# Two attention and feed-forward layers on one core: a loop over batch pairs becomes a straight list of steps, with new score, bias and expert stages

## What was changed

The loop is gone: every engine runs one straight list of steps, in which the four pairs are interleaved in a fixed order, and every buffer use has a fixed place in a table. Both layers now take maxima from scores and weights from turned scores, with 64 rows per half of the heads (six products of parts, a row for the maximum, a spare), so that two halves lie on different rows of TensorE. Layer 0's bias and mask are added by matmuls of a constant selector with bfloat16 bias windows into 32 output rows at a time. Chunks grow from four heads to eight. The split of queries and keys subtracts in the accumulator on TensorE in place of GpSimd. The split of the maxima and the normalizing go to GpSimd. The experts go in four units of two chunks; DMAs spread the router's weights, VectorE multiplies gate and up, and GpSimd the weight. The value bias is folded into the output row. Inputs of all pairs are loaded at the start.

```diff
-            with pe.Fori(1, PAIRS - 1) as i:
-                body(i)
-            body(PAIRS - 1)
...
+            scores(0, 1, 0, 0)
+            turned(0, 0, 0, 0)
+            project("Q", 0, 2)
+            scores(0, 1, 0, 1)
+            project("Q", 0, 3)
+            turn_max(0, 0, 1)
+            project("K", 1, 2)
...
+            def add_bias(dst, t, c):
+                for hh in range(2):
+                    h = HALF * hh + 4 * c
+                    for g in range(4):
+                        pe.matmul(dst[32 * g:32 * g + 32, hh], stack4, bias[t][:, g, h:h + 4],
+                                  start=True, stop=False, skip_group_check=True)
+
+            def products(dst, left, right, l, b, c):
+                tok = slice(b * SEQ, (b + 1) * SEQ)
+                for j in range(4):
+                    for hh in range(2):
+                        r = slice(64 * hh, 64 * hh + 64)
+                        ins = pe.matmul(dst[:, hh, j * SEQ:(j + 1) * SEQ], left[r, 4 * c + j, tok], right[r, 4 * c + j, tok],
+                                        start=(l == 1), stop=True, skip_group_check=True)
+                return ins
...
+            def scores(l, p, b, c):
...
+                dst = fill(pe, f"S{l}{p}{b}{c}")
+                if l == 0:
+                    add_bias(dst, "S", c)
...
+                filled(products(dst, q, k, l, b, c), f"S{l}{p}{b}{c}")
...
+            def turned(l, p, b, c):
...
+                if l == 0:
+                    add_bias(dst, "T", c)
+                if c == 0:
+                    pe.wait_ge(sem(f"max{l}{w}{b}_in"), 16 * (p // 2 + 1))
+                filled(products(dst, stacks[f"K{l}{w}"], stacks[f"Q{l}{w}"], l, b, c), f"T{l}{p}{b}{c}")
...
+            def less_part(t, n, l, p):
+                pe.wait_ge(sem(f"{t}{('top', 'mid')[n]}{l}"), p + 1)
...
+                pe.matmul(at(f"{t}{l}{p}")[:, 0:TOK], negib, parts(t, l, p)[:, n], start=False, stop=True,
+                          skip_group_check=True).then_inc(sem(f"{t}{('less', 'rest')[n]}{l}"), 1)
...
+            def context(l, p, b, c):
...
+                for hh in range(2):
+                    for j in range(4):
+                        out = dst[32 * j:32 * j + 32, 0:TOK].rearrange("p (qb a i) -> p qb a i", a=2, i=32)[:, :, hh]
+                        ins = pe.matmul(out, va[:, p % 2, b, l, 4 * hh + j, 16 * c:16 * c + 32], pt[:, hh, j],
+                                        start=(c == 0 and hh == 0), stop=(c == 1), skip_group_check=True)
...
+            def split_max(l, p, b):
...
+                pool.tensor_copy(to[:, 0], src).then_inc(sem(f"max_top{l}"), 1)
+                pool.wait_ge(sem(f"max_top{l}"), 2 * p + b + 1)
+                pool.tensor_tensor(rest, src, to[:, 0], ALU.subtract).then_inc(sem(f"max_rest{l}"), 1)
...
+            def weigh(p, u):
...
+                pool.tensor_tensor(h[:].rearrange("p (c t) -> p c t", c=2), h[:].rearrange("p (c t) -> p c t", c=2),
+                                   cbS[:, p % 2, 2 * u:2 * u + 2], ALU.mult).then_inc(sem("weighted"), 1)
...
+            def spread_weights(p):
...
+                for e in range(EXPERTS):
+                    r = 64 * (e % 2)
+                    src = combT[e:e + 1, p % 2].unsqueeze(1).broadcast_to([1, 64, TOK])
+                    sp.dma_start(cbS[r:r + 64, p % 2, e // 2], src).then_inc(sem(f"spread{p % 2}_in"), 16)
...
+            def row_max(l, p, b, c):
...
+                free(dve.tensor_reduce(mx[:, l, p % 2, b, c].rearrange("p a j -> p (a j)"),
+                                       src[:].rearrange("p a (j k) -> p (a j) k", j=4), AX.X, ALU.max), use)
...
+            load(wg[:], wg_d, "moe")
+            load(wu[:], wu_d, "moe")
+            load(wd[:], wd_d, "moe")
+            load(swd[HID:128], swd_d, "moe")
+            load(ident[:], ident_d, "ident")
+            load(consts[:].bitcast(U16), consts_d, "consts")
+            load_ctx(0)
```

More of the change, by code:

```diff
@@ L54, in sem @@
             return sems[name]
[L56 to L70, removed]
@@ L120, in fill @@
[L120 to L134, removed]
@@ new lines, in normalize @@
+            def normalize(n, p):
+                if n == 0 and p == 0:
+                    pool.wait_ge(sem("half"), 1)
+                pool.wait_ge(sem(f"variance{n}"), p + 1)
+                pool.tensor_tensor(rstd[:, p], ve[:, p], half[:], ALU.pow).then_inc(sem(f"rstd{n}"), 1)
+                pool.wait_ge(sem(f"rstd{n}"), p + 1)
+                for b in range(2):
+                    ins = pool.tensor_scalar(xn[:, p, b], xr[:, p, b], mv[:, p, b, 0:1], rstd[:, p, b:b + 1],
+                                             ALU.subtract, ALU.mult)
+                ins.then_inc(sem(f"norm{n}"), 1)
@@ new lines, in _ @@
+            normalize(3, 0)
+            router_norm(0)
+            residual(1, 2)
+            normalize(1, 2)
+            weigh(0, 0)
+            normalize(3, 1)
+            router_norm(1)
+            residual(1, 3)
+            weigh(0, 1)
+            normalize(1, 3)
+            weigh(0, 2)
+            residual(2, 2)
+            normalize(2, 2)
+            weigh(0, 3)
+            residual(2, 3)
+            weigh(1, 0)
+            normalize(2, 3)
+            weigh(1, 1)
+            weigh(1, 2)
@@ new lines, in weights @@
+            def weights(l, p, b, c):
+                use = f"T{l}{p}{b}{c}"
+                src = read(act, use)
+                old = user_before(f"p{l}{p}{b}{c}")
+                if old is not None:
+                    ol, op, ob, oc = (int(n) for n in old[1:])
+                    if oc == 0:
+                        act.wait_ge(sem(f"context{ol}"), 2 * op + ob + 1)
+                    else:
+                        read(act, f"C{ol}{op}{ob}")
+                free(act.activation(at(f"p{l}{p}{b}{c}")[:].rearrange("p a j q -> p a (j q)"), src[:], ACT.Exp), use)
@@ new lines, in _ @@
+            turned_x(0, 3)
+            turned_ctx(3)
+            value_rows(1)
+            last_part("K", 1, 1)
+            weights(0, 0, 0, 0)
+            top_part("K", 1, 2)
+            turned_max(0, 0, 1)
+            top_part("Q", 0, 2)
+            mid_part("K", 1, 2)
+            top_part("Q", 0, 3)
+            mid_part("Q", 0, 2)
+            turned_max(0, 1, 0)
+            mid_part("Q", 0, 3)
+            weights(0, 0, 0, 1)
+            last_part("K", 1, 2)
+            weights(0, 0, 1, 0)
@@ new lines, in _ @@
+            weights(0, 0, 1, 1)
+            turned_max(0, 1, 1)
+            weights(0, 1, 0, 0)
+            weights(0, 1, 0, 1)
+            top_part("K", 0, 3)
+            last_part("Q", 0, 2)
+            last_part("Q", 0, 3)
+            weights(0, 1, 1, 0)
+            weights(0, 1, 1, 1)
+            mid_part("K", 0, 3)
+            top_part("K", 1, 3)
+            last_part("K", 0, 3)
+            turned_x(1, 0)
+            gelu(0, 0)
+            mid_part("K", 1, 3)
+            turned_max(0, 2, 0)
@@ new lines, in _ @@
+            gelu(0, 1)
+            turned_x(1, 1)
+            gelu(1, 0)
+            gelu(1, 1)
+            weights(0, 2, 0, 0)
+            turned_x(2, 0)
+            weights(0, 2, 0, 1)
+            top_part("Q", 1, 0)
+            mid_part("Q", 1, 0)
+            last_part("Q", 1, 0)
+            turned_x(2, 1)
+            last_part("K", 1, 3)
+            top_part("Q", 1, 1)
+            turned_gate()
+            mid_part("Q", 1, 1)
+            last_part("Q", 1, 1)
+            turned_max(0, 2, 1)
@@ new lines, in _ @@
+            turned_max(0, 3, 0)
+            turned_max(0, 3, 1)
+            turned_max(1, 0, 0)
+            turned_max(1, 0, 1)
+            weights(1, 0, 0, 0)
+            weights(1, 0, 0, 1)
+            turned_max(1, 1, 0)
+            weights(1, 0, 1, 0)
+            weights(1, 0, 1, 1)
+            turned_max(1, 1, 1)
+            weights(0, 2, 1, 0)
+            weights(1, 1, 0, 0)
+            value_rows(2)
+            weights(0, 2, 1, 1)
+            weights(1, 1, 0, 1)
+            weights(1, 1, 1, 0)
@@ new lines, in _ @@
+            weights(1, 1, 1, 1)
+            turned_x(3, 0)
+            weights(0, 3, 0, 0)
+            weights(0, 3, 0, 1)
+            weights(0, 3, 1, 0)
+            router_tanh(0)
+            value_rows(3)
+            gate_silu(0, 0)
+            turned_weights(0)
+            weights(0, 3, 1, 1)
+            turned_x(1, 2)
+            gate_silu(0, 1)
+            gate_silu(0, 2)
+            gelu(2, 0)
+            turned_x(3, 1)
+            gelu(2, 1)
+            gate_silu(0, 3)
+            turned_x(1, 3)
@@ new lines, in _ @@
+            last_part("Q", 1, 3)
+            turned_max(1, 2, 0)
+            weights(1, 2, 0, 0)
+            turned_max(1, 2, 1)
+            weights(1, 2, 0, 1)
+            weights(1, 2, 1, 0)
+            turned_max(1, 3, 0)
+            weights(1, 2, 1, 1)
+            turned_max(1, 3, 1)
+            weights(1, 3, 0, 0)
+            weights(1, 3, 0, 1)
+            weights(1, 3, 1, 0)
```

(391 more changed lines are left out.)

1805 lines of the change are left out of this document (852 added, 953 removed), and 25 rows, old and new, of the table SLOTS.

## The program it belongs to

```python
# H = 16 heads of 8; ln = layer norm without weights
def attn(q, kv, l):
    Q, K, V = heads(q @ Wq + bq), heads(kv @ Wk + bk), heads(kv @ Wv + bv)
    e = Q @ K.T / sqrt(8)
    if l == 0:
        e = where(mask, finfo.min, e + rpe_table[bucket(k - q)])
    return merge(softmax(e) @ V) @ Wo + bo

def moe(x):
    s = sigmoid(l2norm(x) @ l2norm(gate_w).T)          # 16 experts
    w = top8(s) / sum(top8(s))
    y = sum_e w[e] * ((silu(x @ w_gate[e]) * (x @ w_up[e])) @ w_down[e])
    return y + (silu(x @ sw_gate) * (x @ sw_up)) @ sw_down

x = x + attn(ln(x), ctx, 0)
x = x + (gelu(ln(x) @ U1 @ V1 + b1) @ U2) @ V2 + b2
x = x + attn(ln(x), ctx, 1)
x = x + moe(ln(x))
```

## Baseline

| | |
|---|---|
| median of three runs | 288.98 us (287.04 to 290.43) |
| the profiled execution's own time | 288.98 us |
| its span in the trace | 287.2 us |
| TensorE matmul busy | 208.0 us (72%) |
| VectorE busy | 173.5 us (60%) |
| ScalarE busy | 128.2 us (45%) |
| GpSimd busy | 82.9 us (29%) |
| mean granted TensorE clock | 0.851 of full speed |
| largest wait of TensorE, on normalized tokens from VectorE | 20.2 us in 9 waits |
| second, on layer 0's exponentials from ScalarE | 10.0 us in 7 waits |

### Profiler output for the unedited kernel

One profiled execution on the slowest core, in us unless ns is written; L12 is line 12 of the kernel. 1 busy time (PEld: TensorE's weight loads), 2 busy tenths in 40 slices (PEclk: granted clock), 3 DMA queues, 4 the chain that ended last, 5 costly groups with the idle time before them and its releaser, 6 DMA issues. The chain is left out here.

```text
span 287.2 us, 4710 instructions
## 1 busy us (share of the span) xinstructions
PE 208.0 (72%) x1541; PEld 152.8 (53%) x1541; DVE 173.5 (60%) x509; ACT 128.2 (45%) x272; POOL 82.9 (29%) x110
## 2 busy tenths in 40 slices
PE   2823778645878687967888797866985978682996
PEld 1422555433657456645667575553764765262683
DVE  4656874138885855488857634578578355715642
ACT  2510655416676581345673832353464621341420
POOL 1402673338154321142452312050522021001000
PEclk9955598785999999968899797978699999586699
DMA  4653711204001220210012200200020002000000
GB/s 123 188 143 85 261 41 45 64 21 94 3 4 47 70 51 0 55 57 0 3 26 68 58 12 0 55 19 2 4 54 5 0 2 60 14 4 0 1 0 18
DMA packets 21895, 12.61 MB, mean 44 GB/s; under 512 B 2966, under 2 KB 20998, under 8 KB 21878
## 3 DMA queue, kind: packets, MB, share of 16 engines
q1 hardware_dynamic: 20790, 11.88, 15.7%
q10 hardware_dynamic: 1088, 0.52, 0.7%
HBM read 5.44 MB, written 0.54 MB: 21 GB/s over the span
## 5 line engine op out<-in xcount | busy, mean ns | idle before, releaser
L412 POOL TENSOR_TENSOR es<-es,mx 128x512 f32<-128x512 f32 x32 | 33.3, 1054 | 37.4 <-DVE mx L715 37.0
L846 DVE TENSOR_TENSOR hT<-gb,bank 128x256 f32<-128x256 f32 x32 | 13.4, 421 | 31.5 <-PE bank L1114 14.1
L1030 PE MATMUL bank<-ident,es 128*128 128x128 f32 x128 | 24.3, 336 | 10.2 <-ACT es L538 10.0
L538 ACT ACTIVATE es<-es 128x512 f32<-128x512 f32 x32 | 19.0, 626 | 26.6 <-POOL es L412 26.5
L371 POOL TENSOR_TENSOR rstd<-ve,half 128x2 f32<-128x2 f32 x16 | 11.2, 698 | 68.2 <-DVE ve L702 67.9
L582 ACT ACTIVATE gth<-bank 128x256 f32<-128x256 f32 (+1 forms) x36 | 13.3, 383 | 32.5 <-PE bank L1100 32.3
L1055 PE MATMUL bank<-pt,va 128*32 128x128 f32 x512 | 27.5, 310 | 0.0
L1100 PE MATMUL bank<-xnT,wg 128*128 128x256 f32 (+1 forms) x72 | 25.9, 445 | 0.0
L1030 PEld LDWEIGHTS bank<-ident,es 128*128 128x128 f32 x128 | 18.3, 174 | 14.1 <-ACT es L538 13.8
L720 DVE TENSOR_TENSOR es<-bank,biasq 128x512 f32<-128x512 f32 x32 | 21.2, 684 | 7.3 <-PE bank L1014 7.3
L1055 PEld LDWEIGHTS bank<-pt,va 128*32 128x32 f32 x512 | 22.4, 123 | 2.9 <-issue 1.2
(11 more groups left out here) (131 smaller groups left out, 384.5 us busy)
## 6 DMA issues: line engine op xcount, KB each, us to landing
kst<-ksp SPq DMA_DIRECT2D x24, 64.0 KB, 2.6
qst<-qsp SPq DMA_DIRECT2D x48, 32.0 KB
kst<-ksp SPq DMA_DIRECT2D x48, 32.0 KB
qst<-qsp SPq DMA_DIRECT2D x24, 64.0 KB, 2.6
biasq<-rel_bias_scratch SPq DMA_DIRECT2D x2, 512.0 KB, 4.6
wg<-in_wg SPq DMA_DIRECT2D x1, 544.0 KB, 4.1
wu<-in_wu SPq DMA_DIRECT2D x1, 544.0 KB, 5.7
wd<-in_wd SPq DMA_DIRECT2D x1, 512.0 KB, 5.9
```

Source lines behind the costliest of these rows:

```text
L412: pool.tensor_tensor(es[:, b, h], es[:, b, h], mx[:, 0, b, h].unsqueeze(2).broadcast_to([128, 4, SEQ]), ALU.subtract).then_inc(sem(f"less0 ...
L538: act.activation(es[:, b, h], es[:, b, h], ACT.Exp, scale=-1.0).then_inc(sem(f"p0{b}"), 1)
L1030: ins = pe.transpose(dst[:, s * SEQ:(s + 1) * SEQ], es[:, b, 4 * c + s], ident[:])
```

## Expected

TensorE was taken to bound the kernel after the start: 74 us of its work goes, 51 comes, leaving about 185. A 33 us start holds 12; the other 173 at about 81% busy take 213: 246 us, range 226 to 272.

## Timing with the edit

Run time went up by 20.5%.

The kernel after the change takes 347.0 us in the median of 12 runs (342.9 to 349.2), the kernel before 288.2 us (284.2 to 290.5): a ratio of 1.205, with a 95% interval of 1.199 to 1.212. The ratio compares fast runs alone, those within 1.5% of the fastest of their kernel. The change makes the kernel slower by a fifth.

A forecast was written before the change was run, and what follows sets the result against it.

The forecast's parts named there:

- the spreading of router weights, 8.4: On TensorE: spreading the router weights is removed, taking 8.4 us of the 73.9 us removed in all.
- the new order: Independent pairs beside each other fill waits on other engines' chains; 173 us of work at about 81% busy take 213 us.
- the start: Loading before the scores: about 33 us granted with 12 of work; identity behind expert weights, bias still through memory.
- The named way to slower: On TensorE: neither row halves nor bias column groups overlap, adding 28 + 48 us, about 325 us; slower in all 0.11.
- the 512 products: TensorE score products of 64 rows by 128 columns: 27 us if row halves run side by side, otherwise 55.
- the 256 bias matmuls: TensorE bias products of 512 columns into 32 output columns each, four column groups overlapping: 16 us.
- the subtractions in the splits of queries and keys: On TensorE: 32 subtractions in the splits, at the spread's 0.26 us, add 8 us.
- its step of 0.25 us: Bias products on TensorE: with four column groups overlapping, 64 steps of 0.25 us were estimated, 16 us.
- TensorE's busy time: Whole kernel: 74 us goes and 51 comes, so TensorE falls from 208.0 to about 185 us.
- the additions: Work added on TensorE: products 27 us, bias products 16, subtractions in the splits 8, together 51 us.
- the work that was to stay as it was: TensorE's work outside the removals: it was busy 208.0 us before, of which 73.9 were to be removed.

## Looking back

### Why the prediction was wrong

The forecast was 246 us, faster; measured were 347.0 us, slower than 288.2.

**The main cause.** The change spreads the router's weights by 16 DMAs per pair, each of which reads one partition of on-chip memory 64 times. A pair's 1 MB is there about 34 us after its first DMA, for each of the four pairs. GpSimd waits 134.5 us for it in all, and the sync engine's queue is held meanwhile. With these DMAs left out the kernel took 219.3 us in place of 347.0; with the same DMAs reading 64 partitions 255.5, in one run; with the weights stored to device memory and spread from there, and nothing else changed, 267.9. So 127.7 us are the spreading, and about 79 of them (347.0 - 267.9) go away with another source.

**The step that failed.** The prediction took "the spreading of router weights, 8.4" off TensorE's sum and gave the DMAs that replace it no price. It then let the new order fill the waits, with TensorE 81% busy after the start. The DMAs made new waits instead: TensorE was busy 167.5 of the 304.9 us after the start, 55%. The diff showed it: 64 DMAs of 64 KB, 4 MB in all, from one partition each, on the only queue that also carries the stacks, the maxima and the stores. No row shown of the kernel before has such a DMA, but its shape could have been named as a way to slower. The Trainium skill's page "SBUF — State Buffer", section "Door 1: The DMA port swizzle (why `[64,N]` ≈ `[32,N]`)", says that DMA bandwidth depends on how many of 16 ports the partitions reach, and gives 27.6 GB/s at 1 MiB for partitions 0 to 3, which lie behind one port. Measured here were 36.8 GB/s (32 DMAs of 65,536 bytes issued in 57.03 us, in the run where GpSimd did not wait for them), which agrees in kind and lies above that figure; consecutive DMAs read consecutive partitions, so more than one port may be in use. No run here tells one port from one partition.

**The named way to slower was another.** It was that the score products on the two halves of TensorE's rows, and the bias matmuls into its four groups of 32 columns, would run one after the other, for 325 us. They overlap: the 512 products took 28.7 us (27 were forecast, 55 without overlap), the 256 bias matmuls 21.6 us (16 were forecast, 64 without overlap), the subtractions in the splits of queries and keys 8.8 us (8). The bias took 35% more than forecast; its step of 0.25 us for four matmuls side by side had no row behind it, and 0.34 was measured. The time came out beyond 325 us for a different reason.

**What was right.** TensorE's busy time was forecast at about 185 us and is 182.4, though in part by luck: the additions took 59.1 us in place of 51, and the work that was to stay as it was fell from 134.1 to 123.3 us, which the prediction did not foresee and no run explains. With the spreading left out TensorE is busy 155.0 of the 176.8 us after the start, 88%, where 81% was assumed: the interleaved list does fill the waits. Moving the normalizing and the splits of the maxima to GpSimd did not stop that run from reaching 219.3 us. With the spreading done through memory the time, 267.9 us, is still 22 above the forecast of 246.

**The start was mis-sized.** 33 us were granted; the first bias matmul, with which the scores begin, ran at 41.2 us. The copies of the bias windows on VectorE filled 35.1 to 41.0 us, after the trip through memory. With the spreading left out the first bias matmul comes no sooner, at 42.4 us, so the start has no part in the 127.7 us.

### What to carry to other kernels

When work moves from an engine to DMAs, price the DMAs too: how many partitions they read, and what stands behind them in the same queue. Here a broadcast of one on-chip row to 64 partitions was much faster from device memory; the matmul of the kernel before, 8.4 us of TensorE, was not tried in the new order. A slow DMA costs twice, once for whoever needs its data and again for every transfer behind it: here the queue was enough for 90 of the 128 us even with nobody waiting for the data.

### What the runs showed of the hardware

A DMA's issue on the sync engine is not a fixed cost: at 64 KB the median was 0.60 us when the spreads read 64 partitions or device memory, and 1.91 us, up to 2.5, when each read one partition 64 times. A packet of 1 KB took 0.075, 0.046 and 0.49 us in the same three cases. The busy share of the DMA engines says little of what they move: 0.66 to 0.78 with 30 to 38 GB/s in the four stretches of the spreads, against 0.23 with 54 GB/s from 41 to 137 us.

TensorE's own work was dearer beside the waits. The mean granted clock from 298 to 337 us, where it worked 9 of 39 us, was 0.59, so mostly the lower of its two levels (1.2 GHz); with the spreading left out it was 1.00 (2.4 GHz) in the last 80.8 us, where it worked 73.2. As many records, 1,875, were busy 182.4 us with the waits and 170.3 without, those of the experts' down projection 20.6 and 16.6.
